# A mixture-of-experts layer of a transformer: one block of engine programs in place of three

**Profile.** One profiled execution on the slowest core, in us unless ns is written; L12 is line 12 of the kernel. 1 busy time (PEld: TensorE's weight loads), 2 busy tenths in 40 slices (PEclk: granted clock), 3 DMA queues, 4 the chain that ended last, 5 costly groups with the idle time before them and its releaser, 6 DMA issues. The chain is left out here.

```text
span 3111.7 us, 38802 instructions
## 1 busy us (share of the span) xinstructions
PE 2514.9 (81%) x14030; PEld 1242.4 (40%) x14136; DVE 1556.1 (50%) x3207; ACT 1117.4 (36%) x1996; POOL 465.2 (15%) x437
## 2 busy tenths in 40 slices
PE   5773238899999999995243699994599999979998
PEld 3553223234343434442232444543244444434544
DVE  6997145655555555532605521117577777721110
ACT  1111124144444444442120133332156666653332
POOL 3555442000000000000542200004100000000000
PEclk8985569699999999997566799996599999989999
DMA  1001228412121121101123000001301111100000
GB/s 37 1 0 43 67 67 271 145 50 73 55 68 60 60 70 54 48 23 64 35 60 87 0 0 0 0 0 51 107 20 56 41 51 47 30 13 0 0 0 27
DMA packets 140266, 146.38 MB, mean 47 GB/s; under 512 B 31617, under 2 KB 97502, under 8 KB 139352
## 3 DMA queue, kind: packets, MB, share of 16 engines
q1 hardware_dynamic: 135000, 139.64, 14.8%
q0 software_dynamic: 5120, 4.76, 0.5%
HBM read 98.70 MB, written 45.14 MB: 46 GB/s over the span
## 5 line engine op out<-in xcount | busy, mean ns | idle before, releaser
L1610 DVE TENSOR_REDUCE smaa_table<-bank 128x4 f32<-128x512 f32 x576 | 377.6, 688 | 358.3 <-PE bank L1592 275.4
L1676 ACT ACTIVATE smaa_probs<-bank 128x512 f32<-128x512 f32 x576 | 324.0, 597 | 513.5 <-PE bank L1666 367.3
L1610 DVE TENSOR_REDUCE smba_table<-bank 128x4 f32<-128x512 f32 x576 | 369.8, 688 | 113.7 <-PE bank L1592 85.6
L1676 ACT ACTIVATE smba_probs<-bank 128x512 f32<-128x512 f32 x576 | 315.9, 600 | 206.2 <-PE bank L1666 143.4
L1692 PE MATMUL bank<-smaa_probs,smaa_vs 128*64 128x512 f32 (+3 forms) x1536 | 319.1, 508 | 4.3
L1592 PE MATMUL bank<-smbo_ks,smbo_qs 84*128 84x512 bf16 (+2 forms) x896 | 242.5, 322 | 31.3 <-PEq L1326 20.7
L162 DVE SCALAR_TENSOR_TENSOR ffn_act<-bank,g_s,ffn_gate 128x512 f32<-128x512 f32 x64 | 48.0, 751 | 402.7 <-ACT ffn_gate L200 383.3
L1592 PE MATMUL bank<-smao_ks,smao_qs 72*128 72x512 bf16 (+2 forms) x896 | 240.6, 319 | 8.6 <-DVE smaa_table L1610 4.6
L1663 PE MATMUL bank<-smao_qs,smao_ks 74*128 74x512 bf16 (+3 forms) x768 | 232.7, 332 | 4.2 <-DMA smao_qs<-sma_m 2.0
L1663 PE MATMUL bank<-smbo_qs,smbo_ks 86*128 86x512 bf16 (+3 forms) x768 | 231.1, 331 | 4.6 <-ACT smba_probs L1676 2.8
L208 ACT ACTIVATE ffn_act<-bank,g_sh 128x512 f32<-128x512 f32 x128 | 87.9, 687 | 387.7 <-PE bank L263 387.7
(11 more groups left out here) (329 smaller groups left out, 3684.7 us busy)
## 6 DMA issues: line engine op xcount, KB each, us to landing
sma_v<-smap_vout SPq DMA_DIRECT2D x8, 2048.0 KB, 8.6
smaa_vs<-sma_v SPq DMA_DIRECT2D x16, 1024.0 KB, 10.3
smaa_spread<-sma_r SPq DMA_DIRECT2D x64, 256.0 KB
smao_qs<-sma_q SPq DMA_DIRECT2D x64, 144.0 KB
smao_ks<-sma_k SPq DMA_DIRECT2D x64, 144.0 KB
smbo_qs<-smb_q SPq DMA_DIRECT2D x64, 144.0 KB
smbo_ks<-smb_k SPq DMA_DIRECT2D x64, 144.0 KB
moe_outs<-moe_zeros SPq DMA_DIRECT2D x4, 1024.0 KB, 7.3
```

What stands on the lines that cost most here:

```text
L1610: nc.vector.tensor_reduce(out, src, AX.X, ALU.max).then_inc(m_taken, 1)
L1676: nc.scalar.activation(probs[:, g % NPB, n * 512:(n + 1) * 512], psS[(first_unit(g) + n) % NS][:, :], ACT.Exp).then_inc(p_ready, 1)
```

**Timings so far.**

| what | value |
|---|---|
| median of three runs | 3105.83 us |
| the profiled execution | 3113.39 us, span 3111.7 us |
| mean granted clock of TensorE in it | 0.882 of full speed |
| busy share of the span | PE 81%, DVE 50%, ACT 36%, POOL 15% |
| 40 slices of 77.8 us, PE busy in tenths | 5773238899999999995243699994599999979998 |
| the same, POOL | 3555442000000000000542200004100000000000 |

**Task.**

```python
x = x + gated_attention(layernorm(x))
x = x + expert_ffn(layernorm(x))        # the change acts here
x = x + attention_b(layernorm(x))
x = x + expert_ffn(layernorm(x))        # and here, same weights
...                                     # attention, ternary ffn, attention, ternary ffn

def expert_ffn(inputs):                 # E = 8 experts, I = 512
    residual = tokens = inputs.reshape(-1, 128)
    tokens = layer_norm(tokens, ln_gamma, ln_beta)      # a second norm
    logits = tokens @ gate_weight.T
    probs = softmax(logits)
    top1 = argmax(logits)
    onehot = one_hot(top1, E)
    rank = sum((cumsum(onehot, axis=0) - onehot) * onehot, axis=-1)
    keep = rank < CAPACITY                              # 256
    weight = probs[top1] * keep
    slot = where(keep, rank, 0)
    dispatch[top1, slot] += tokens * keep
    h = gelu(einsum('ech,ehi->eci', dispatch, wi))
    expert_out = einsum('eci,eih->ech', h, wo)
    return residual + weight * expert_out[top1, slot]
```

**Change tried.** One block with one program per engine replaces the three. Statistics are taken once per tile, in four groups of eight tiles; the second norm's variance is worked out from the first's (variance times rstd squared, plus epsilon), and both norms and the residual are one scale and bias per token, applied by ScalarE. Gamma and beta are applied by ScalarE when it copies a turned tile (per partition). Each chunk is routed by itself, its counts carried on from the chunk before, and its four scatters are issued once it is routed. The softmax weight travels with the token's row and scales the expert's result. Weights of all eight experts, rows and results have a buffer each; the weight loads are issued near the start. The results' order in DRAM is (partition, tile), so that one partition's four rows of a chunk are one piece of 2 KB. The loops are written out.

```diff
-    W = D + 1
+    W = D + 2
+    GT = 2 * TPC
+    NGR = NT // GT
...
+        wi, wo = m.sb("wi", [P, NE, I]), m.sb("wo", [P, NE, IT, D])
+        dsp = m.sb("dsp", [P, NE, ST, W])
+        home = m.sb("home", [P, NE, ST], U32)
+        dT = m.sb("dT", [P, 2, CAP])
+        hid = m.sb("hid", [P, 2, IT, CAP])
+        eo = m.sb("eo", [P, NE, ST, D])
+        back = m.sb("back", [P, NT, D])
...
+                sp.wait_ge(cleared, 1)
+                sp.dma_start(tok_dram.rearrange("(p s) d -> p (s d)", p=P), zeros[:, 0:SLOTS * W // P]).then_inc(blank, 16)
+                for e in range(NE):
+                    sp.dma_start(wi[:, e, :], ins["L0_ffn_wi"][e]).then_inc(w_in[e], 16)
+                    sp.dma_start(wo[:, e, :, :], ins["L0_ffn_wo"][e].rearrange("(c p) d -> p c d", p=P)).then_inc(w_in[e], 16)
+                for half in out_dram.rearrange("(o p s) d -> o p (s d)", o=2, p=P):
+                    sp.dma_start(half, zeros[:, 0:res.T * D // P // 2]).then_inc(zeroed, 16)
+                sp.wait_ge(scattered, 16 * NT)
+                for e in range(NE):
+                    sp.dma_start(dsp[:, e, :, :], tok_dram[e * CAP:(e + 1) * CAP, :].rearrange("(p s) d -> p s d", p=P)).then_inc(d_in[e], 16)
+                sp.wait_ge(zeroed, 32)
+                sp.wait_ge(eo_sent, 16 * NE * ST)
+                for k in range(NCH):
+                    sp.dma_start(back[:, k * TPC:(k + 1) * TPC, :],
+                                 out_dram.rearrange("(p t) d -> p t d", p=P)[:, k * TPC:(k + 1) * TPC, :]).then_inc(came[k], 16)
...
+            @block.vector
+            def _(dve):
+                step = [0]
...
+                def statistics(g):
+                    for t in range(g * GT, (g + 1) * GT):
+                        last = dve.bn_stats(stats[:, t, :], X[:, t, :])
...
+                    dve.tensor_scalar(var1[:, s], mv[:, s, 1], EPS, None, ALU.add).then_inc(var_ready, 1)
+
+                def scales(g):
...
+                    dve.wait_ge(root, 2 * g + 2)
+                    then(dve.tensor_tensor(nscale[:, s], rstd1[:, s], rstd2[:, s], ALU.mult))
+                    dve.tensor_scalar(xscale[:, s], rstd1[:, s], 1.0, None, ALU.add)
+                    dve.scalar_tensor_tensor(xbias[:, s], mv[:, s, 0], -1.0, rstd1[:, s], ALU.mult, ALU.mult)
+                    dve.scalar_tensor_tensor(nbias[:, s], mv[:, s, 0], -1.0, nscale[:, s], ALU.mult, ALU.mult).then_inc(scales_ready, 1)
...
+                def choose(k):
+
+                    dve.wait_ge(l_ready, k + 1)
+                    logits = psL[k % 2][:, 0:TPC * NE].rearrange("p (t e) -> p t e", e=NE)
+                    then(nc.vector.tensor_reduce(best[:, k, :], logits, AX.X, ALU.max))
+                    nc.vector.tensor_tensor(away[:, k, :, :], logits, over_e(best[:, k, :]), ALU.subtract).then_inc(away_ready, 1)
+                    dve.wait_ge(away_ready, k + 1)
+                    then(nc.vector.scalar_tensor_tensor(candidates[:, k, :, :], away[:, k, :, :], 0.0, over_t, ALU.is_equal, ALU.mult))
+                    then(nc.vector.tensor_reduce(first[:, k, :], candidates[:, k, :, :], AX.X, ALU.max))
+                    if k:
+                        nc.vector.tensor_copy(chosen[:, k, :, 0:1], counted[:, k - 1, :, TPC:TPC + 1])
+                    then(nc.vector.tensor_tensor(by_t(chosen[:, k, :, 1:TPC + 1]), over_e(first[:, k, :]), over_t, ALU.is_equal))
+                    then(nc.vector.tensor_tensor_scan(counted[:, k, :, :].rearrange("p e t -> p (e t)"), keepmask[:, :, :].rearrange("p e t -> p (e t)"),
+                                                      chosen[:, k, :, :].rearrange("p e t -> p (e t)"), 0.0, ALU.mult, ALU.add))
+                    dve.sem_inc(count_ready, 1)
+                def place(k):
+
+                    tiles = slice(k * TPC, (k + 1) * TPC)
+                    dve.wait_ge(exp_ready, k + 1)
+                    then(nc.vector.tensor_reduce(sums[:, k, :], powers[:, k, :, :], AX.X, ALU.add))
+                    nc.vector.reciprocal(tok[:, tiles, D + 1:D + 2].rearrange("p t o -> p (t o)"), sums[:, k, :])
+                    dve.wait_ge(r_ready, k + 1)
+                    ranks = psR[k % 2][:, 0:NE * TPC].rearrange("p (e t) -> p e t", e=NE)
+                    then(nc.vector.tensor_tensor(mine[:, k, :, :], by_t(ranks), by_t(chosen[:, k, :, 1:TPC + 1]), ALU.mult))
+                    then(nc.vector.tensor_reduce(rank[:, k, :], mine[:, k, :, :], AX.X, ALU.add))
+                    nc.vector.tensor_scalar(late[:, k, :], rank[:, k, :], float(CAP), 2.0 * SLOTS, ALU.is_ge, ALU.mult)
+                    then(nc.vector.scalar_tensor_tensor(slot[:, k, :], first[:, k, :], -float(CAP), rank[:, k, :], ALU.mult, ALU.add))
+                    then(nc.vector.scalar_tensor_tensor(slot[:, k, :], slot[:, k, :], float(NE * CAP), late[:, k, :], ALU.add, ALU.add))
+                    nc.vector.tensor_copy(to_slot[:, tiles], slot[:, k, :]).then_inc(routed, 1)
+                statistics(0)
...
+                statistics(1)
+                scales(0)
+                statistics(2)
+                scales(1)
+                choose(0)
+                place(0)
+                statistics(3)
+                scales(2)
+                choose(1)
+                place(1)
+                scales(3)
+                choose(2)
+                for k in range(2, NCH):
+                    if k + 1 < NCH:
+                        choose(k + 1)
+                    place(k)
+
+                for e in range(NE):
+                    dve.wait_ge(d_ready, e + 1)
+                    nc.vector.tensor_scalar(home[:, e, :], dsp[:, e, :, D:D + 1].rearrange("p s o -> p (s o)"), -1.0, float(res.T), ALU.mult, ALU.add)
+                    for s in range(ST):
+                        last = nc.vector.tensor_scalar(eo[:, e, s, :], psD[e % 2][:, s * D:(s + 1) * D], dsp[:, e, s, D + 1:D + 2], None, ALU.mult)
+                    last.then_inc(eo_ready, 1)
+                dve.wait_ge(n_ready, 2 * NCH)
+                for k in range(NCH):
+                    tiles = slice(k * TPC, (k + 1) * TPC)
+                    dve.wait_ge(came[k], 16)
+                    last = nc.vector.tensor_tensor(X[:, tiles, :], X[:, tiles, :], back[:, tiles, :], ALU.add)
+                last.then_inc(x_ready, 1)
+
+            @block.gpsimd
+            def _(pool):
+                pool.memset(zeros[:, :], 0.0).then_inc(cleared, 1)
+                pool.memset(ones[:, :], 1.0).then_inc(cleared, 1)
...
+                for g in range(NGR):
+                    s = slice(g * GT, (g + 1) * GT)
+                    pool.wait_ge(var_ready, g + 1)
+                    pool.tensor_tensor(rstd1[:, s], var1[:, s], res.minus_half[:, 0:GT], ALU.pow).then_inc(root, 1)
+                    pool.wait_ge(root, 2 * g + 1)
+                    pool.tensor_tensor(var2[:, s], mv[:, s, 1], rstd1[:, s], ALU.mult).then_inc(root_step, 1)
+                    pool.wait_ge(root_step, 3 * g + 1)
+                    pool.tensor_tensor(var2[:, s], var2[:, s], rstd1[:, s], ALU.mult).then_inc(root_step, 1)
+                    pool.wait_ge(root_step, 3 * g + 2)
+                    pool.tensor_scalar(var2[:, s], var2[:, s], EPS, None, ALU.add).then_inc(root_step, 1)
+                    pool.wait_ge(root_step, 3 * g + 3)
+                    pool.tensor_tensor(rstd2[:, s], var2[:, s], res.minus_half[:, 0:GT], ALU.pow).then_inc(root, 1)
+                    if g == 0:
+                        pool.wait_ge(loaded, 64)
+                        pool.tensor_copy(tok[:, :, D:D + 1], marks[:, :].unsqueeze(2)).then_inc(marked, 1)
+                pool.wait_ge(blank, 16)
+                pool.wait_ge(marked, 1)
+                for k in range(NCH):
+                    pool.wait_ge(n_ready, 2 * k + 1)
+                    pool.wait_ge(routed, k + 1)
+                    for t in range(k * TPC, (k + 1) * TPC):
                         pool.indirect_dma_start(out=tok_dram, out_offset=bass.IndirectOffsetOnAxis(ap=to_slot[:, t:t + 1], axis=0),
                                                 in_=tok[:, t, :], in_offset=None, bounds_check=SLOTS - 1, oob_is_err=False).then_inc(scattered, 16)
+                pool.wait_ge(zeroed, 32)
+                for e in range(NE):
+                    pool.wait_ge(eo_ready, e + 1)
+                    for s in range(ST):
+                        pool.indirect_dma_start(out=out_dram, out_offset=bass.IndirectOffsetOnAxis(ap=home[:, e, s:s + 1], axis=0),
+                                                in_=eo[:, e, s, :], in_offset=None, bounds_check=res.T - 1, oob_is_err=False).then_inc(eo_sent, 16)
+
+            @block.scalar
+            def _(act):
+                def norms(k):
+
+                    act.wait_ge(scales_ready, k // 2 + 1)
+                    for t in range(k * TPC, (k + 1) * TPC):
+                        last = nc.scalar.activation(tok[:, t, 0:D], X[:, t, :], ACT.Identity, bias=nbias[:, t:t + 1], scale=nscale[:, t:t + 1])
```

(271 more changed lines are left out.)

245 lines of the change are left out of this document (removed).

**Predicted.** The prediction took GpSimd's token scatters to bound each expert network after the change; earlier scatters, fewer expert waits and a shorter end sum to about 66 us a stage, 132 us for both, giving 2974 us, range 2945 to 3015 us.

**Effect.** Change in run time: -4.5%.

The changed kernel takes 2971.28 us (median of four runs, 2969.31 to 2972.8), the kernel before 3107.72 us beside it. The ratio is 0.9554, 95% interval 0.954 to 0.9569: 136 us less.

The account below looks back on a forecast made before the run.

Parts of the forecast that it names:

- The scatters keep their price and bound the stage: In each expert network, the 32 token scatters still cost 32 x 1.28 = 41 us on GpSimd, which bounds.
- The first scatter 26 us into the stage: In each expert network, the first token scatter can start at 26 us into the stage, where it was at 84 us.
- A chunk's routing: On VectorE and ScalarE, some 4 us a chunk, an estimate, below the 5.1 us of the chunk's four scatters on GpSimd.
- 58 us saved by that start: In each expert network, the last token scatter is issued at about 67 us instead of 125 us, 58 us saved.
- Experts at TensorE's pace, the waits for results worth 3 to 4 us: In the eight experts, TensorE keeps 3.8 us each; one buffer each takes away only the last waits, 3 to 4 us.
- Reading back in pieces of 2 KB and eight wide adds about 4 us, two block ends less about 1 us: At each expert network's end, 2 KB reads and eight wide adds save about 4 us, two block ends less about 1 us.
- loading the weights ahead: In the expert networks, the prediction gave no saving of its own to loading the weights ahead.
- The way to a slower end: Token scatters beside weights, VectorE and ScalarE issue at 3 us or more; a 200 us stage gives 3120 us; slower 0.02.

**Why the prediction came out.**

The forecast was 2974 us (2945 to 3015 us) from 3106 us, and the kernel takes 2971 us. The main cause of the gain is that the 32 indirect transfers, which scatter the tokens and which GpSimd issues one every 1.28 us, start 24.9 us into an expert network, no longer 84.1 us: 59.2 us of the 70.4 us that the first network lost. Point by point:

- **The scatters keep their price and bound the stage** (41 us before and after). Right: both stretches are 40.8 us long. With every second scatter left out (one run) the kernel took 2951.09 us, some 20 us less, and the scatters then waited for the routing: the last one ended 10.9 us sooner. So the issuing was the limit, and the routing would bind 11 us a network below it.
- **The first scatter 26 us into the stage, estimated from small operations.** It is 24.9 us. Right too in what opens it: GpSimd's reciprocal roots of the last group's variances, which it ends at 265.0 us, 6.8 us after chunk 0 has its slots. A chunk's routing, forecast at some 4 us against 5.1 us for its four scatters, takes 4.4 us.
- **58 us saved by that start.** Right in size. The forecast did not part it, the runs did. With the scatters held back until all chunks were routed the kernel took 3025.63 us: scattering a chunk while later ones are routed is worth 54 us of the 136 us. The other half of the earlier start is faster routing, and the old kernel shows a good part of that: with GpSimd's gamma and beta operations moved into ScalarE's copies, and nothing else of the change, it took 3077.5 us, 33 us less than the kernel before beside it. Some 28 of them are 2 us in each of seven chunks, in both networks, in which VectorE's four norm operations took 3.14 us and not 1.11 us, while GpSimd worked on 128x512 values. The Trainium skill, page "SBUF — State Buffer", section "Who interferes with whom", has it that a tensor_scalar of VectorE in a two-port mode and a GpSimd operation take one port pair in turn, each for a whole instruction; these rows agree, with 1.42 us for the longest of the 32 operations beside GpSimd and at most 0.35 us for all 32 without it.
- **Experts at TensorE's pace, the waits for results worth 3 to 4 us.** The waits were there, but they were sized too low. Putting them back into the new kernel made it 2983.25 us, 12 us more, so 6 us a network; the traces agree, with 32.9 us from the first to the last result scatter before and 26.9 us after. (The whole stretch of the experts gained 5.1 us, since the first result came 0.8 us later behind the token scatters.) The forecast took 3.8 us an expert as the old pace, from the times at which VectorE copied the results. With two buffers these copies ran ahead; GpSimd's scatters went one expert every 4.37 us and ended 7 us behind the last copy. An expert's results cost GpSimd two issues of 1.28 us and then 2.03 us until they have landed, 4.28 us together, above TensorE's 3.73 us.
- **Reading back in pieces of 2 KB and eight wide adds about 4 us, two block ends less about 1 us.** This is the step that failed, and only its sum hid it (5 us, measured 6.1 us): that the total came out here is luck. With pieces of 512 bytes the kernel took 2970.8 us, the same. What went is part of the gap between the last result scatter and the first rows back, from 8.6 us to 4.3 us, once no block ends there. All of it lies ahead of the reads: they are issued 5.6 us after the last scatter before and 1.35 us after, and take 3.0 us to the first add in both. That the block end made these 4.2 us is what remains when the size of the pieces and GpSimd's wait for the landing are ruled out (with the wait put back the reads were still issued after 1.35 us); it was not tried alone. The wide adds bring 1.5 us (9.4 us from first to last add before, 7.9 us after), and 0.3 us less pass until the next stage begins.
- **Nothing was charged to loading the weights ahead.** Right: with weights and rows of the last four experts asked for late the kernel took 2971.03 us.
- **The way to a slower end**, scatters that issue at 3 us or more beside VectorE, ScalarE and 4 MB of weights, did not come: they are issued every 1.28 us. The DMA engines had most of the loads behind them, with a share of 0.93 in the 25 us before the first scatter and 0.09 beside them. The same page of the Trainium skill, section "SBUF: two separate sides", warns that GpSimd cannot write descriptors while VectorE runs a two-port operation. No run here shows such a delay, and beside these scatters VectorE has only short operations, mostly of 0.2 us.

The terms that were measured by themselves, 54 us for scattering beside the routing, 33 us for GpSimd's wide operations (in the old kernel), 12 us for the result waits and 12 us for the ends (2 x 6.1, from the traces), leave about 25 of the 136 us, an estimate, since terms of different kernels are added. These 25 us must lie ahead of the first scatter, where the second pass of statistics and VectorE's two norm passes and adds are gone, and VectorE is busy 16.5 us before the first scatter, where it was 68.1 us. How these 25 us part between them was not tried.

**What to carry to other kernels.**

Where one engine issues a long row of indirect transfers while all others stand idle, look first at when it starts. Here its length was the same in both kernels (32 x 1.28 us), and what counted was how early the first transfer could go: route in pieces, carry the counts on, and look at what that engine must do ahead of its first transfer. Wide elementwise work on GpSimd can cost time on VectorE too, here 2 us a chunk on the engine that set the pace; the per-channel scale and bias cost less in a copy that ScalarE made anyhow. When you read an engine's pace from a trace, take the rows of the engine that ends last, not of one that runs ahead into buffers. Where a stage ends in a write and the next begins with a read of it, a block end in between can cost more than the shape of the read: here some 4 us, by elimination, against nothing.

**What the runs showed of the hardware.**

The longest case of VectorE held up beside GpSimd was not in the change at all. In the attention stage behind the first network VectorE's norm operations are held up beside one fill on GpSimd, in both kernels (14.51 us for the longest in each). The changed kernel's timeline:

```profile
366.42 13.74 POOL L1398 MEMSET smao_ks<- 128x16384 bf16 x1
366.49 15.56 DVE L88 TENSOR_SCALAR smap_h<-g_x,smap_ln_mv,smap_ln_rstd 128x128 f32<-128x128 f32 x4 [1.16 <-POOL smap_ln_rstd L67]
...
382.09 0.71 PEld L1464 LDWEIGHTS bank<-g_ident,smap_h 128*128 128x128 f32 x4 [36.34 <-DVE smap_h L88]
```

Four operations that take 1.1 us elsewhere take 15.56 us, the longest of them 14.51 us, and TensorE waits for them. The fill reads nothing and only writes. Moving it was not tried.

TensorE's granted clock at the experts was 0.50 (the level of 1.2 GHz) for their first 10.8 us and 0.99 (2.4 GHz) after, in the changed kernel, much as before (0.50 for 10.4 us, then 1.00). Until then TensorE had worked at 0.50 or stood idle. With the weights and rows of the last four experts asked for late it rose some 3 us sooner in the first network. From the last token scatter to the first result scatter that run took 15.3 us in the first network and 17.3 us in the second, with the same code; the changed kernel took 17.5 and 17.0 us. So shifts of some 2 us a network between runs need no cause in the change, and smaller differences in one trace should not be read as one.
